# A graph layer with experts: the tail in five parts, and scale and shift on an expert tile's input

### Which function is being tuned?

```python
# x: 3125 nodes x 256; 50000 edges with 8 types; 8 experts (256 -> 1024 -> 256), 2 chosen for each node
xn = layernorm(x)
x = x + gnn(xn, ...) + mix(xn, ...)          # edge attention, and linear attention over all nodes
xt = layernorm(x)
probs = softmax(xt @ Wr + br)
top_p, top_idx = top_k(probs, 2)
weights = top_p / top_p.sum(-1)
xn2 = (xt - mean(xt)) * rsqrt(var(xt) + eps)   # the experts' own norm
xe = xn2 * ln_g[e] + ln_b[e]                   # for each expert e
h = gelu(xe @ W1[e] + b1[e])
y = h @ W2[e] + b2[e]
x = x + sum of weights * y over the two chosen experts
```

### Which lines change?

The tail is cut into five parts of five tiles. For each part VectorE combines, takes statistics, chooses two experts and works out row numbers; between the steps of one part stand those of the next. ScalarE applies both norms straight from x (the second norm's spread comes from the first's variance by a formula, not from a second pass of statistics) and TensorE turns tiles and makes logits for each part into its own PSUM bank. Ranks are carried from part to part by a scan. The softmax is replaced by the exponential of the second best logit's distance. A row carries its eight gate weights, so both scatters of a tile go out when its part is routed. In the loop VectorE moves a tile's first weights unscaled, and applies scale and shift when it copies the transposed tile out of PSUM; the 128 small matmuls for the shifted bias are gone.

```diff
-XW = D + 4
+XW = D + X + 4
+CH = 5
...
             sp.wait_ge(out_init, 32)
-            sp.wait_ge(xs_normed, 1)
+            sp.wait_ge(rows_normed, NT)
             sp.dma_start(b1_rows, b1.rearrange("e (c p) -> (e c) p", p=P)).then_inc(b1_in, 16)
             sp.dma_start(b2_all.rearrange("p e d -> p (e d)"),
                          b2.rearrange("(o e) d -> o (e d)", o=1).broadcast_to([P, X * D])).then_inc(b2_in, 16)
-            sp.wait_ge(send_ready, 1)
+            sp.wait_ge(ends_ready, 1)
             sp.dma_start(out[N:N + P, :], xs_pad[:, 0:D]).then_inc(out_init, 16)
             sp.dma_start(x_rows[X * XR:X * XR + P, :], xs_pad).then_inc(out_init, 16)
...
-            s1_u, s2_u = slot_u
-            pool.wait_ge(send_ready, 1)
-            pool.wait_ge(xs_normed, NT)
-            for j in range(NT):
-                n = P if j < NT - 1 else LASTN
-                g.indirect_dma_start(out=x_rows, out_offset=bass.IndirectOffsetOnAxis(ap=s1_u[0:n, j:j + 1], axis=0),
-                                     in_=xs[0:n, j, :], in_offset=None).then_inc(sent, 16)
-            pool.wait_ge(send_ready, 2)
-            for j in range(NT):
-                n = P if j < NT - 1 else LASTN
-                g.indirect_dma_start(out=x_rows, out_offset=bass.IndirectOffsetOnAxis(ap=s2_u[0:n, j:j + 1], axis=0),
-                                     in_=xs[0:n, j, :], in_offset=None).then_inc(sent, 16)
+            for c in range(NT // CH):
+                pool.wait_ge(routed, c + 1)
+                for j in range(CH * c, CH * c + CH):
+                    pool.wait_ge(rows_normed, j + 1)
+                    n = P if j < NT - 1 else LASTN
+                    for w in range(2):
+                        g.indirect_dma_start(out=x_rows, out_offset=bass.IndirectOffsetOnAxis(ap=slot_u[0:n, w, j:j + 1], axis=0),
+                                             in_=xs[0:n, j, :], in_offset=None).then_inc(sent, 16)
             pool.wait_ge(out_init, 16 * (4 + X))
 
 
...
+            def combine(c):
+                some = slice(c * CH * H, (c + 1) * CH * H)
+                iv = inv[:, some]
+                step(v.tensor_scalar(iv, cells[:, some, DH], 1e-12, None, ALU.add))
+                step.settle()
+                step(v.reciprocal(iv, iv))
+                step.settle()
+                part = cells[:, some, 0:DH]
+                step(v.tensor_tensor(part, part, iv.unsqueeze(2).broadcast_to([P, CH * H, DH]), ALU.mult))
+                step.settle()
+                to = x_sb[:, c * CH:(c + 1) * CH, :].rearrange("p j (h d) -> p (j h) d", h=H)
+                step(v.tensor_tensor(to, to, part, ALU.add))
+                step.settle()
+                if c == NT // CH - 1:
+                    dve.sem_inc(x1_ready, 1)
+
+            def spreads(c):
+
+                some = slice(c * CH, (c + 1) * CH)
+                for j in range(c * CH, (c + 1) * CH):
+                    step(v.bn_stats(stats_z[:, j, :], x_sb[:, j, :]))
+                step.settle()
+                m0, m1, s0, s1 = (stats_z[:, some, k] for k in (1, 4, 2, 5))
+                mn, gp, va = mean[:, some], gap[:, some], spread_v[:, some]
+                step(v.tensor_tensor(mn, m0, m1, ALU.add))
+                step(v.tensor_tensor(gp, m0, m1, ALU.subtract))
+                step(v.tensor_tensor(va, s0, s1, ALU.add))
+                step.settle()
+                step(v.tensor_scalar(mn, mn, 0.5, None, ALU.mult))
+                step(v.tensor_tensor(gp, gp, gp, ALU.mult))
+                step(v.tensor_scalar(va, va, 1.0 / D, None, ALU.mult))
+                step.settle()
+                step(v.scalar_tensor_tensor(out=va, in0=gp, scalar=0.25, in1=va, op0=ALU.mult, op1=ALU.add))
+                step.settle()
+                step(v.tensor_scalar(roots[:, c, 0], va, LN_EPS, None, ALU.add))
+                step(v.tensor_scalar(roots[:, c, 1], va, 1.0 + LN_EPS, LN_EPS * LN_EPS, ALU.mult, ALU.add))
+                step.settle()
+                dve.sem_inc(spread_known, 1)
+
+            def scales(c):
+                dve.wait_ge(rooted, c + 1)
+                step(v.reciprocal(roots[:, c], roots[:, c]))
+                step.settle()
+                step(v.scalar_tensor_tensor(out=shift[:, c], in0=mean[:, c * CH:(c + 1) * CH].unsqueeze(1).broadcast_to([P, 2, CH]),
+                                            scalar=-1.0, in1=roots[:, c], op0=ALU.mult, op1=ALU.mult))
+                step.settle()
+                dve.sem_inc(scales_ready, 1)
+
+            def over_x(t):
+                return t.unsqueeze(2).broadcast_to([P, CH, X])
+
+            def x_row(t):
...
+            def choose(c):
+                some = slice(c * CH, (c + 1) * CH)
+                lg = pr[:, some]
+                dve.wait_ge(logits_made, CH * (c + 1))
+                step(v.tensor_tensor(lg, psum[:, BANK[c], 0:CH * X].rearrange("p (t x) -> p t x", x=X), x_row(br_sb), ALU.add))
+                step.settle()
+                step(v.tensor_reduce(best, lg, AX, ALU.max))
+                step.settle()
...
+            combine(0)
+            spreads(0)
...
+            for c in range(NT // CH):
+                if c + 1 < NT // CH:
+                    combine(c + 1)
+                    spreads(c + 1)
+                choose(c)
+                if c + 1 < NT // CH:
+                    scales(c + 1)
+                route(c)
...
-            def copy_xT(i, par):
+            def copy_xT(i, par, e_reg):
                 dve.wait_ge(xgT_made, i + 1)
-                v.tensor_copy(xgT[:, par], psum[:, 0, 0:D].rearrange("p (a n) -> p a n", a=KC)).then_inc(xgT_copied, 1)
-
-            def scale_w1(i, par, e_reg):
+                for a in range(KC):
+                    last = v.tensor_scalar(xgT[:, par, a], psum[:, 0, a * P:(a + 1) * P], ln_cols[:, 0, bass.ds(e_reg, 1), a],
+                                           ln_cols[:, 1, bass.ds(e_reg, 1), a], ALU.mult, ALU.add)
+                last.then_inc(xgT_copied, 1)
+
+            def move_w1(i, par, e_reg):
                 if not isinstance(i, int) or i > 1:
                     dve.wait_ge(f1_made, 2 * i - 2)
-                for c in range(KC):
-                    last = v.tensor_scalar(w1_now[:, par, c], w1_sb[:, bass.ds(e_reg, 1), c, :].rearrange("p a f -> p (a f)"),
-                                           ln_cols[:, 0, bass.ds(e_reg, 1), c], None, ALU.mult)
-                last.then_inc(w1_scaled, 1)
+                v.tensor_copy(w1_now[:, par].rearrange("p c f -> p (c f)"),
+                              w1_sb[:, bass.ds(e_reg, 1)].rearrange("p a c f -> p (a c f)")).then_inc(w1_moved, 1)
...
+            roots_of(0)
+            for c in range(NT // CH):
+                normed(c)
+                if c + 1 < NT // CH:
+                    roots_of(c + 1)
+                rows_of(c)
+                raise_second(c)
...
-            pe.wait_ge(w1_loaded, 16 * X)
-            pe.wait_ge(ln_loaded, 32)
-            for e in range(X):
-                for f in range(FC):
-                    for c in range(KC):
-                        last = mm(psum[:, 0, e * FC + f:e * FC + f + 1], w1_sb[:, e, c, f * P:(f + 1) * P], ln_cols[:, 1, e, c:c + 1], c == 0, c == KC - 1)
-                last.then_inc(w1_used, 1)
...
+            for c in range(NT // CH):
+                turn_y(c * CH)
+                for j in range(c * CH, (c + 1) * CH):
+                    if j + 1 < (c + 1) * CH:
+                        turn_y(j + 1)
+                    logits(j)
+                ranks(c)
```

More of the change, by code:

```diff
@@ L251, in gps_layer @@
         yT = at(Z0 + 26 * XW + 512, 2, KC, P)
+        upper = at(Z0 + 26 * XW + 1024, P)
         b1_rows = at(0, P)[0:X * FC]
@@ L255, in gps_layer @@
         Z1 = Z0 + 26 * XW + 1792
-        rt = [at(Z1 + n * NT * X, NT * X) for n in range(9)]
-        small = [at(Z1 + 9 * NT * X + n * NT, NT) for n in range(14)]
+        late = Region(Z1, 50368)
+        inv = late(NT * H)
+        pr = inv.rearrange("p (t x) -> p t x", x=X)
+        top = late(CH, 2, CH, X)
+        marked = late(2, CH, X)
+        best = late(CH)
+        runner, e2 = late(NT), late(NT)
+        gate = late(CH, 2, CH)
+        seen = late(2, X, CH + 1)
+        keep = late(X, CH + 1)
+        passed = late(2, X, CH + 1)
+        rank = late(CH, X)
+        code = late(2, CH)
+        slot_f = late(2, CH)
+        slot_u = late(2, NT).bitcast(U32)
+        order, offset, ntx, cumx, cx, sm, here_rows = (late(X) for _ in range(7))
+        mean, gap, spread_v = late(NT), late(NT), late(NT)
+        roots, shift = late(CH, 2, CH), late(CH, 2, CH)
+        stats_z = late(NT, 6)
+        ge = late(FT, X)[0:1]
+        et, rw = late(FT)[0:1], late(FT)[0:1]
         w1_sb = at(A0, X, KC, F)
@@ L262, in gps_layer @@
         xg = at(Z0, 4, XW)
-        xgT = at(Z0 + 1040, 2, KC, P)
+        xgT = at(Z0 + 4 * XW, 2, KC, P)
         hT = at(Z0 + 8720, 2, FC, P)
@@ L285, in gps_layer @@
```

(240 more changed lines are left out.)

65 lines of the change are left out of this document (3 added, 62 removed).

### What does the profiler show before the change?

The page is one execution under the profiler, slowest core; times in us unless marked ns, Lnnn a source line. Parts: engine busy times, 40 slices in busy tenths (PEclk is TensorE's granted clock), DMA queues, the critical chain, the costliest instruction groups (busy, mean ns, idle before and its releaser), DMA issues.

```text
span 1378.5 us, 24985 instructions
## 1 busy us (share of the span) xinstructions
PE 1246.6 (90%) x7388; PEld 961.7 (70%) x7389; DVE 740.3 (54%) x2024; ACT 595.7 (43%) x1551; POOL 566.7 (41%) x538
## 2 busy tenths in 40 slices
PE   8999998799899999999999838792999999999996
PEld 6544444466666677777776517791999999999995
DVE  6831221477878798888887777501333333333331
ACT  2323332356665666666665625400433333333331
POOL 0000004777777777777777100364222222222222
PEclk9999999889999999999998965555999999999998
DMA  6333444445545545545444338322122222222221
GB/s 237 157 126 139 154 192 149 126 131 144 138 138 138 138 136 140 136 133 143 133 134 134 122 154 335 110 90 76 31 35 35 38 38 35 36 37 38 35 36 22
DMA packets 69728, 155.06 MB, mean 112 GB/s; under 512 B 14845, under 2 KB 41845, under 8 KB 64143
## 3 DMA queue, kind: packets, MB, share of 16 engines
q0 software_dynamic: 30816, 70.11, 21.8%
q1 hardware_dynamic: 38832, 83.92, 17.2%
HBM read 108.03 MB, written 45.95 MB: 112 GB/s over the span
## 4 chain that ended last, share of the span: by engine, by line
PE 61%; DVE 10%; POOL 3%; issue 3%; ACT 1%; DMA 1%; DVEq 0%; ACTq 0%; POOLq 0%; SPq 0%
PE psum L1442 59%; DVE arena L871 2%; POOL expert_rows L571 2%; POOL expert_rows L576 2%; DVE arena L882 1%; PE psum L1671 1%; PE psum L1711 1%; DVE arena L861 1%; DMA expert_rows<-arena 1%; ACT arena L1332 1%; DVE arena L1022 1%; DVE arena L1018 1%; PE psum L1662 0%; DVE arena L864 0%; DVE arena L827 0%
## 5 line engine op out<-in xcount | busy, mean ns | idle before, releaser
L1442 PE MATMUL psum<-arena 128*128 128x128 f32 (+9 forms) x6827 | 1186.7, 320 | 53.2 <-DVE arena L882 30.9
L1442 PEld LDWEIGHTS psum<-arena 128*128 128x128 f32 (+4 forms) x6827 | 900.1, 180 | 304.2 <-issue 188.2
L561 POOL DMA_INDIRECT arena<-node_rows,idx_i x416 | 412.2, 991 | 138.3 <-issue 122.5
L585 POOL DMA_INDIRECT out<-arena x56 | 96.2, 1717 | 324.5 <-DVE arena L1244 286.1
L1425 ACT ACTIVATE arena<-psum,arena 128x128 f32<-128x128 f32 x448 | 126.2, 371 | 197.9 <-PE psum L1442 197.7
L871 DVE TENSOR_TENSOR arena<-arena 128x256 f32<-128x256 f32 x416 | 148.3, 418 | 2.0 <-ACT arena L1395 2.0
L1332 ACT COPY arena<-psum 128x792 f32 x104 | 85.1, 818 | 144.1 <-PE psum L1442 144.0
L1241 DVE TENSOR_TENSOR arena<-psum,arena 128x256 f32<-128x256 f32 x56 | 23.8, 425 | 222.7 <-PE psum L1442 222.7
L1326 ACT ACTIVATE arena<-iota_r,ndl 128x128 f32<-128x128 f32 x416 | 132.3, 394 | 0.8 <-issue 0.8
L1291 ACT COPY arena<-psum 128x512 f32<-128x512 f32 x100 | 58.3, 587 | 115.7 <-PE psum L1442 115.6
L1233 DVE TENSOR_SCALAR arena<-arena 128x1024 f32 x112 | 79.6, 753 | 42.0 <-PE psum L1442 25.7
(11 more groups left out here) (238 smaller groups left out, 702.2 us busy)
## 6 DMA issues: line engine op xcount, KB each, us to landing
node_rows<-arena SPq DMA_DIRECT2D x24, 1056.0 KB, 3.9
arena<-in_w SPq DMA_DIRECT2D x16, 1024.0 KB, 8.9
arena<-local_destinations SPq DMA_DIRECT2D x52, 256.0 KB
arena<-expert_rows SPq DMA_DIRECT2D x56, 130.0 KB, 2.0
arena<-node_rows,idx_i POOLq DMA_INDIRECT x416
arena<-item_runs SPq DMA_DIRECT2D x26, 128.0 KB
out<-arena SPq DMA_DIRECT2D x1, 3072.0 KB
arena<-in_x SPq DMA_DIRECT2D x4, 640.0 KB, 15.3
```

What stands on the lines that cost most here:

```text
L561: g.indirect_dma_start(out=ring[:, place(n, k), :], out_offset=None, in_=h_tab, in_offset=bass.IndirectOffsetOnAxis(ap=idx_i[:, i:i + 1], ...
L585: g.indirect_dma_start(out=out, out_offset=bass.IndirectOffsetOnAxis(ap=tok_u[:, par:par + 1], axis=0), in_=y_out[:, par], in_offset=None, ...
L1442: return t_.matmul(o, lhsT, rhs, start=first, stop=last, **kw)
```

### What were the times without the change?

| what | value |
|---|---|
| time, median of 3 runs (lowest, highest) | 1381.98 us (1381.38, 1383.66) |
| the profiled execution: its time, its span | 1380.42 us, 1378.5 us |
| busy: PE, DVE, ACT, POOL | 1246.6, 740.3, 595.7, 566.7 us |
| combination of 25 tiles: from, to | 806.84, 822.9 us |
| statistics of 25 tiles (L642) | 8.3 us, 411 ns each |
| tile loop of norm, transpose, logits: from, to | 833.5, 864.1 us |
| router, ranks, row numbers: from, to | 864.15, 881.7 us |
| granted clock of PE, 812 to 948 us and 975 to 1020 us | 0.50 and 1.00 |
| loads of 1024 KB of weights (page, part 6) | 16, 8.9 us to landing |
| DMA share, 812-830, 830-840, 840-850, 850-860, 860-870 us | 0.67, 1.00, 1.07, 0.68, 0.20 |

### Faster or slower?

The edit saved 2.9% of the run time.

| | before | after |
|---|---|---|
| time, median (lowest, highest), runs | 1381.92 us (1381.38, 1383.66), 4 | 1342.55 us (1340.06, 1343.07), 4 |
| the profiled execution: its time, its span | 1380.42, 1378.5 us | 1343.07, 1341.3 us |
| first combination begins | 806.84 us | 809.87 us |
| first scatter, last scatter (start of its issue) | 881.72, 948.89 us | 831.67, 896.12 us |
| first expert matmuls | 959.25 us | 921.89 us |

The ratio is 0.9709, 95% interval 0.9693 to 0.9726: 39.4 us less. The last two lines of the table say where: the tail lost 40.4 us, and the loop behind it is as long as before. This execution came 3 us later to its tail than the one of before, in code that the change doesn't touch.

A forecast was written before the change was run, and what follows sets the result against it. PE bounds the loop, so no gain there; the tail runs stage after stage. Loads and stores from 863 to 908, biases and pad rows to 918, first expert matmuls near 921 instead of 959.3: 38 us less, 1343 us, range 1329 to 1358.

The forecast's parts named there:

- the loop is worth nothing: Expert loop: PE has no idle time in 360 us and VectorE's scaling waits for it, so no gain was taken.
- The way named to a slower end: Expert loop: scale before a tile's matmuls makes PE wait 0.9 us in 56 tiles, 50 us back, 1394 us; slower 0.04.
- a part costs VectorE about 13 us: Tail: 3.2 us of combination, 2.8 of statistics, some 28 small operations at about 0.23, with waits.
- the 889 of the sum: Tail: the time in us near which the last of five parts is routed, the first near 834.
- The first part was taken at 27 us: Tail, beginning to first routing: norm, transposes and logits run behind one another, so the first part is routed near 834.
- the loads and the store, early before, become late: Tail: five experts' first-weight loads and the stores of sums start near 863 us, formerly 823, when all is combined.
- forecast to land at 918: End of the tail: biases and pad rows, queued behind loads and store that last to 908, take until 918 us.
- where 45 had been given: Tail: DMA queues, formerly full for about 34 us, were given 45 us with scatters beside them, to 908.
- PE's products for the bias, which end before the scatters do, are worth nothing.: Tail: removing PE's matmuls for the shifted bias was taken to gain nothing.
- The forecast sum: Tail: first expert matmuls start near 921 us instead of 959.3, 38 us less, giving 1343 us.
- The tail was forecast at 114 us: From the first combination, at 806.8 us before the change, to the first expert matmuls, forecast near 921.
- where three had been given: End of the tail: from the pad rows at 918 us to the first expert matmuls near 921.

### Why was the prediction right, and where a step of it failed?

The main cause of the gain: the tail between the first combination and the first expert matmuls shrank from 152.4 to 112.0 us, because the 50 scatters, which took 67 us behind everything else, now run under VectorE's routing of the later parts, and because TensorE's matmuls for the shifted bias, which would then have come last, are gone. The first scatter is issued 21.8 us after the tail begins instead of 74.9. With the loop's half of the change alone (scale and shift on the transposed tile, no bias matmuls) the kernel took 1381.61 us beside 1382.19; with the five-part tail alone 1358.52, a tail of 130.7 us; with both 1342.55, a tail of 112.0.

- That the loop is worth nothing was forecast because TensorE had no idle time there. It held: TensorE's idle time stayed 0.0, and the part from the first expert matmuls to the end took 419.4 us after 419.3. The way named to a slower end, a wait of TensorE for scale and shift on every tile, did not appear.
- That a part costs VectorE about 13 us was estimated from rows of 25 tiles; 13.1 to 13.2 was measured. Four such parts behind the first, forecast to be routed near 834, give 886 and not the 889 of the sum, and the last part was routed at 882.2: nothing of a next part stands in it, and it took 11.2 us. The first part was taken at 27 us from the beginning of the tail to its routing and took 21.5: norm, transposes and logits of the first part ran under the second part's combination.
- That the loads and the store, early before, become late and then set the end was right. They were forecast at 863 us and started at 861.6; the pad rows (eight stores by SyncE into the rows behind each expert's own), queued behind them, were forecast to land at 918 and landed at 916.8. Counted from the beginning of the tail, which came 3 us late here, that is 51.7 us instead of 56 and 107.0 instead of 111. The DMA engines were full for 50 us (share 1.02 from 862 to 912), where 45 had been given. With the store cut to a 24th, which leaves the other sums out of the output, the tail fell from 112.0 to 102.1 us while the last scatter was issued where it was (1329.64 us, where two sets of runs of the changed kernel gave 1342.55 and 1339.92).
- The step that failed: "PE's products for the bias, which end before the scatters do, are worth nothing." It was judged in the old order, where they ran from 875 to 930 us beside scatters that were issued until 949. TensorE's timeline of the kernel before:

```profile
875.33 54.61 PE L1442 MATMUL psum<-arena 128*128 128x1 f32 x256
```

  In the new order they would have come last. With them (and the scaled weights) put back into the five-part tail the kernel took 1358.52 us: the tail was 130.7 us instead of 112.0, with TensorE in those products from 878.3 to 933.1. Worth nothing alone, their removal is worth 16 to 19 us once the scatters are early. The forecast sum never charged them, so the sum came out well, but a reader who kept the old bias path on the word of that sentence would have lost two fifths of the gain.
- That the total agrees within half a microsecond (1343 forecast, 1342.55 measured) is partly luck. The tail was forecast at 114 us and took 112: the pad rows landed 4 us sooner than forecast, and from there to the first expert matmuls it took 5.1 us where 3 had been given. The profiled execution came 3 us late to the tail, and a second set of runs gave 1339.92.

Why not more: two strands end within 6 us of each other. In the changed kernel the pad rows, behind the loads and the store, land at 916.8, and GpSimd's DMA queue, which carries the scatters, moves its last packets between 910 and 912, some 15 us behind the start of the last issue, where the kernel before needed 6.0 to the landing. With the store cut to a 24th, the pad rows landed at 903.5 and the last packets of the scatters moved between 900 and 902. With all combinations ahead of the rest, the loads start 33 us earlier, counted from the beginning of the tail, and no longer count, but the first scatter is issued 14 us later, and the last one lands 106.9 us behind the beginning of the tail, where the pad rows had landed at 107.0: 1339.66 us, a tail of 111.9. This edit traded one end for the other, and that both came out equal is chance. The Trainium skill, "Trainium Kernel Development and Optimization", Key Constraints, says that transfers issued from SyncE's, ScalarE's and GpSimd's queues run on the same 16 DMA engines and interleave. The trace agrees: from 880 to 885 us SyncE's queue took 80% of the 16 engines' time and GpSimd's 24%, and the DMA share stood at 1.01 to 1.06 in each stretch of 10 us from 870 to 910.

Three things were not tried: an order with early loads in which the first scatter stays where it is, how much of the shorter tail comes from the parts running side by side and how much from the work that went with it (the 6.4 us between the two rounds of scatters, the second pass of statistics), and what shifts the beginning of the tail between executions (809.87 and 805.83 us with the same code).

### What carries over to other kernels?

When a stage of a tail is moved forward, ask again of everything that was hidden beside it: work that ended 19 us ahead of the last scatter was free, and became the longest strand when the scatters moved. Ask also what the reordering makes later; here the loads behind the last combination moved back by 39 us and became the new end. And where one limit is taken away with no change in time, look for what the edit made later before calling the limit harmless: with the loads 33 us earlier the time stayed, because the same edit issued the scatters 14 us later, and the chain of waits of that run names them.

### What did the runs show of the hardware?

- An issue holds SyncE's sequencer longer when much is in flight. The same store of 3 MB took it 15.5 us to issue before and 20.4 with scatters beside it, and the issues of the eight pad rows 10.1 us in the changed kernel but 4.1 us where all combinations, and so the loads, came early. With the store cut to a 24th its issue took 0.3 us, and the four loads behind it 13.6 instead of 7.7. A queue that is full and holds the next issue fits this; it was not isolated.
- GpSimd's indirect DMA in the loop grew from 1.73 us to 2.10 with the unscaled move of the weights. The groups from 1000 to 1320 us of the kernel before, then of the five-part tail with the old loop, show the short one:

```profile
L585 POOL DMA_INDIRECT out<-arena x44 | 76.0, 1726 | 242.9 <-DVE arena L1244 213.7 <-issue 29.1
```

```profile
L599 POOL DMA_INDIRECT out<-arena x44 | 76.3, 1735 | 242.6 <-DVE arena L1239 213.4 <-issue 29.2
```

  Both kernels with the move have the long one, 2102 ns with both halves of the change and 2090 with the loop's half alone. The Trainium skill, "SBUF — State Buffer", section "SBUF: two separate sides", says that while VectorE copies within SBUF in a mode that takes both ports, GpSimd cannot write the descriptors of its DMA. The longer single instruction of VectorE (1.24 us where two of 0.75 stood) fits that; that a lock is the cause was not isolated here, and the 0.37 us cost nothing: GpSimd was idle for 226 of the 320 us, and the loop is as long as before.
- TensorE's granted clock stood at 0.50, the lower level of 1.2 GHz, from 812 to 948 us of the kernel before, also where the bias products followed one another without a gap for 54.6 us, and from 830 to 920 us of the changed one. It was 1.00, the higher level of 2.4 GHz, from 975 us before (first expert matmuls at 959.3) and from 930 us after (921.9); in both kernels it rose behind the first expert matmuls.
